# The experts' base projection as seven block products in place of eight, and a layer norm scaled ahead of the split

## The diff under test

The base weights are cut in two halves of outputs (`near` = block m, `far` = block m + 8) and two halves of features. The operand is cut in two halves of tokens and the same halves of features. The four output quarters are then built from seven products of quarters: p1, p2, p7, q6, q3, q5, q4, each for eight m, each of 8 slices instead of 16. Four of the seven (p7, q6, q5, q4) take sums of weight quarters: each of their chunks loads two sources, and VectorE adds them (`weights_vector`). The sums of p7 and q6 are stored to DRAM from ScalarE's queue and read again by q6 and q4. The operands of p7, q6, q3 and q5 are differences of quarters, made by VectorE and split by ScalarE and by VectorE or GpSimd (`parts_*`). In the experts' stage `raw` has six buffers in place of four. Partial results stay in SBUF (`U`, `V`, `last_rc`), and VectorE combines them with each product's bank. The `lora_A` product is cut by features (`la`, `lb`), and the `lora_B` rows ride on p2, q3, x and q4. The layer norm ahead of the experts is now multiplied by its scale (step `g`) before it is split; the scale at the output goes. The column sum for the second half's mean is accumulated while the attention's output is made (`x2sum`).

```diff
-    for h in range(2):
-        out += [("l", h, 0, 0)]
-        out += [("f", h, nb, nb) for nb in range(16)]
+    out += [("la", 0, 0, 0), ("lb", 0, 0, 0)]
+    for kind in ("p1", "p2", "p7", "q6", "q3"):
+        for m in range(8):
+            if m == 4 and kind in ("p7", "q3"):
+                out += [("la" if kind == "p7" else "lb", 1, 0, 0)]
+            out += [(kind, 0, m, m)]
+    for m in range(8):
+        out += [("x", 0, m, m), ("q5", 0, m, m)]
+    out += [("q4", 0, m, m) for m in range(8)]
...
-NCH = [5 if kind == "f" else 4 for kind, _, _, _ in PROJ]
+CHUNKS_OF = {"la": 2, "lb": 2, "p1": 2, "p2": 3, "p7": 2, "q6": 2, "q3": 3, "x": 1, "q5": 2, "q4": 3}
+NCH = [CHUNKS_OF.get(kind, 4) for kind, _, _, _ in PROJ]
...
+TWO = ("p7", "q6", "q5", "q4")
+KEPT = ("p7", "q6")
...
+def raw_slots():
+    cycle = [(N_FFN + j) % 4 for j in range(4)] + [4, 5]
+    out, k = {}, 0
+    for n in range(len(CHUNKS)):
+        for j in range(loads_of(n)):
+            out[n, j] = n % 4 if n < N_FFN else cycle[k % 6]
+            k += n >= N_FFN
+    return out
...
+LN2_AT = {0: ["x0", "t0"], 1: ["x1"], 3: ["x2", "c0"], 4: ["x3"], 5: ["c1"], 7: ["c2"], 8: ["c3"], 9: ["c4"], 10: ["q0"], 11: ["q1"],
+          13: ["q2"], 15: ["q3"], 16: ["t1"], 17: ["v"], 18: ["r"], 19: ["g0"], 20: ["g1"], 21: ["g2"], 23: ["g3"]}
+PARTS_AT = {24: ["n3a0"], 25: ["n3b0"], 26: ["n3a1", "n3h0"], 27: ["n3b1"], 28: ["n2a0", "n3h1"], 30: ["n2a1", "n2h0"],
+            31: ["s1a0"], 32: ["n2h1"], 34: ["s1a1"],
+            45: ["q3a0"], 46: ["q3b0"], 47: ["q3h0"], 48: ["q3a1"], 49: ["q3b1"], 50: ["q3h1"], 52: ["n2l0"], 54: ["n2l1"],
+            62: ["a2h0"], 63: ["a2h1"], 78: ["s1h0"], 79: ["s1h1"], 80: ["s1l0"], 82: ["s1l1"]}
+for _t in range(8):
+    PARTS_AT.setdefault(29 + _t, []).append(f"n3l{_t}")
+    PARTS_AT.setdefault(54 + _t, []).append(f"q3l{_t}")
+    PARTS_AT.setdefault(64 + _t, []).append(f"a2l{_t}")
...
+        if kind == "p1":
+            return [near[:, k0:k0 + 4, :]]
+        if kind == "p2":
+            return [near[:, 8 + k0:12 + k0, :]]
+        if kind == "p7":
+            return [far[:, k0:k0 + 4, :], far[:, 8 + k0:12 + k0, :]]
+        if kind == "q6":
+            return [kept_sums[0][m][:, k0:k0 + 4, :], near[:, k0:k0 + 4, :]]
+        if kind == "q3":
+            return [far[:, 8 + k0:12 + k0, :]]
+        if kind == "q5":
+            return [near[:, k0:k0 + 4, :], far[:, k0:k0 + 4, :]]
+        return [kept_sums[1][m][:, k0:k0 + 4, :], near[:, 8 + k0:12 + k0, :]]
...
+        before, jb = RAW_BEFORE[n, j]
+        if jb:
+            e.wait_ge(w_sum, SUM_NO[before] + 1)
+        else:
+            e.wait_ge(w_lo, before + 1)
+            if before in KEEP_NO:
+                kept_there(e, before)
...
+        for j, src in enumerate(weights_of(*CHUNKS[n])):
+            slot = RAW_OF[n, j]
+            raw_free(e, n, j)
+            if j == 0 and kept_before(n) is not None:
+                kept_there(e, kept_before(n))
+            e.dma_start(raw[slot][:, 0:chunk_rows(n), :], src).then_inc(d_w[slot], 16)
...
+    def weights_vector(e, n):
+        if n >= len(CHUNKS) or loads_of(n) == 1:
+            return
+        a, b = raw[RAW_OF[n, 0]], raw[RAW_OF[n, 1]]
+        weights_landed(e, n, 0)
+        weights_landed(e, n, 1)
+        e.tensor_tensor(a[:, :, :], a[:, :, :], b[:, :, :], ALU.add).then_inc(w_sum, 1)
...
+        e.activation(wh[r][:, 0:nk, :], raw[slot][:, 0:nk, :], ACT.Copy).then_inc(w_hi, 1)
+        if n in KEEP_NO:
+            p, c = CHUNKS[n]
+            kind, _, m, _ = PROJ[p]
+            e.dma_start(kept_sums[0 if kind == "p7" else 1][m][:, 4 * c:4 * c + 4, :], raw[slot][:, :, :]).then_inc(d_keep[slot][0], 16)
...
+        if step == "g" and c < 4:
+            e.wait_ge(l_rstd, i + 1)
+            e.tensor_tensor(four(x, c), four(x, c), bc(Rs[:, :], 4), ALU.mult).then_inc(l_scaled, 1)
...
+        if s[:3] == "n3l":
+            e.wait_ge(a_part, A_NO[f"n3h{t // 4}"] + 1)
+            e.wait_ge(v_part, V_NO[f"n2a{t // 4}"] + 1)
+            e.tensor_tensor(XL_[:, t, :], XF0[:, t, :], XH_[:, t, :].bitcast(F32), ALU.subtract).then_inc(p_part, 1)
...
-                    e.tensor_tensor(ev[s][:, :], bank[:, :], rstd_of(h + 1)[:, :], ALU.mult).then_inc(scaled, 1)
...
+        if kind == "p2":
...
+            e.tensor_tensor(r[:, :], bank[:, :], r[:, :], ALU.add).then_inc(v_step, 1)
+            e.wait_ge(v_step, SUMMED + m + 1)
+            e.scalar_tensor_tensor(r[:, :], U[m][:, :], bbs[:, m:m + 1], r[:, :], ALU.add, ALU.add).then_inc(bank_out, 1)
+        if kind == "p7":
+            e.wait_ge(p1_out, m + 1)
+            e.tensor_tensor(V[m][:, :], bank[:, :], U[m][:, :], ALU.subtract).then_inc(bank_out, 1)
+        if kind == "q6":
+            e.wait_ge(bank_out, BANK_NO[P_OF["p7", 0, m]] + 1)
+            e.tensor_tensor(V[m][:, :], bank[:, :], V[m][:, :], ALU.add)
+            e.tensor_tensor(U[m][:, :], bank[:, :], U[m][:, :], ALU.subtract).then_inc(bank_out, 1)
```

More of the change, by code:

```diff
@@ L19 @@
 FLOOR = [1e-20 * 2.0 ** j for j in range(7)]
+NR = 14
+RING_LOADS = [len(range(i, B * NT, NR)) for i in range(NR)]
 U32 = mybir.dt.uint32
@@ new lines, in loads_of @@
+def loads_of(n):
+    return 2 if kind_of(n) in TWO and chunk_rows(n) == 4 else 1
+def raw_slots():
[6 more added lines that the diff above has]
+    return out
+RAW_OF = raw_slots()
+RAW_NO, RAW_BEFORE, SUM_NO, KEEP_NO = {}, {}, {}, {}
+_seen, _in, _kept = {}, [0] * 6, [0] * 6
+for (_n, _j), _s in RAW_OF.items():
+    RAW_NO[_n, _j], RAW_BEFORE[_n, _j] = _in[_s], _seen.get(_s)
+    _in[_s] += 1
+    _seen[_s] = (_n, _j)
+    if _j == 1:
+        SUM_NO[_n] = len(SUM_NO)
+    if _j == 0 and kind_of(_n) in KEPT:
+        KEEP_NO[_n] = _kept[_s]
+        _kept[_s] += 1
@@ new lines @@
+EXPERTS_AT = {47: ["l0"], 48: ["l1"], 73: ["l2"], 74: ["l3"], 75: ["l4"], 76: ["u"], 78: ["ka"], 79: ["kb"], 81: ["kc"], 82: ["x"],
+              83: ["w"], 84: ["w1"], 85: ["r"], 86: ["r1"]}
+PARTS = [s for k in sorted(PARTS_AT) for s in PARTS_AT[k]]
+BY_POOL = ("n3l", "q3l", "a2l")
+V_NO = {s: k for k, s in enumerate(s for s in PARTS if s[2] != "h" and s[:3] not in BY_POOL)}
+A_NO = {s: k for k, s in enumerate(s for s in PARTS if s[2] == "h")}
+P_NO = {s: k for k, s in enumerate(s for s in PARTS if s[:3] in BY_POOL)}
@@ L108, in place @@
     lay(0, P_WO[0] - 1, [("gate", 0, s) for s in range(36)])
-    for i, empty in enumerate(("- -", "", "- - - - - -")):
-        first = (P_WO[0], P_WO[1], P_OF["l", 0, 0])[i]
-        lay(first, P_END[i], steps("ln", i, empty + LN_PLAN) + (steps("experts", i - 1, "- - " * (i - 1) + EXPERTS_PLAN) if i else []))
+    lay(P_WO[0], P_END[0], steps("ln", 0, "- -" + LN_PLAN))
+    lay(P_WO[1], P_END[1], steps("ln", 1, LN1_PLAN) + steps("experts", 0, EXPERTS_PLAN))
+    for k, (p, c) in enumerate(CHUNKS[N_FFN:]):
+        at[p, c] = [("ln", 2, s) for s in LN2_AT.get(k, [])] + [("parts", 0, s) for s in PARTS_AT.get(k, [])]
+        at[p, c] += [("experts", 1, s) for s in EXPERTS_AT.get(k, [])]
     return at
@@ L211, in build @@
     x2d = nc.dram_tensor("x2d", [128, 2, NT, HT], F32).ap()
+    kept_sums = [nc.dram_tensor(f"kept{i}", [8, 128, 8, 128], F32).ap() for i in range(2)]
     base = (nc.sbuf_base + 63) // 64 * 64
@@ L311, in build @@
     rc = [sb([HT]) for _ in range(2)]
+    ev_off = top[0]
     ev = [sb([HT]) for _ in range(2)]
+    raw += [at(ev_off + 2 * KB * i, [4, 128]) for i in range(2)]
+    U = [at(mask_off + 2 * KB * m, [HT]) for m in range(8)]
+    V = [at(176 * KB + 2 * KB * m, [HT]) for m in range(4)] + [at(qr_off + 2 * KB * m, [HT]) for m in range(4)]
+    x2sum = at(176 * KB, [HT])
+    last_rc = [at(16 * KB + 2 * KB * m, [HT]) for m in range(8)]
     assert top[0] - mask_off >= 64 * KB
@@ L1204, in build @@
     ROWS_A = [6, 8, 10, 10] + [8] * 4
-    PARTS = [2, 2, 2, 4]
-    N_ADDS = [sum(PARTS[:q]) for q in range(5)]
+    PIECES = [2, 2, 2, 4]
+    N_ADDS = [sum(PIECES[:q]) for q in range(5)]
     def gate_buffer(g):
@@ L1280, in pairs_vector @@
                 lo_vector(e, q - 2, 0, 1)
-            for c in range(PARTS[q]):
+            for c in range(PIECES[q]):
                 times_x_vector(e, q, c)
@@ L1393, in chunk_rows @@
-    def chunk_rows(n):
-        return 1 if CHUNKS[n][1] == 4 else 4
+        kind, h, m, nb = PROJ[p]
+        if kind in ("la", "lb"):
+            k0 = (8 if kind == "lb" else 0) + 4 * c
+            return [wl[:, k0:k0 + 4, :]]
+        if P_FFN > p:
+            return [(wo if kind == "o" else wqkv)[nb][:, 4 * c:4 * c + 4, :]]
+        near, far, k0 = wb[m], wb[m + 8], 4 * c
+        if kind == "x" or c == 2:
+            return [(far if kind in ("x", "q3") else near)[:, 16:17, :]]
+        if kind == "p1":
+            return [near[:, k0:k0 + 4, :]]
@@ new lines, in kept_before, with kept_there, raw_free @@
+    def kept_before(n):
+        p, c = CHUNKS[n]
+        kind, _, m, _ = PROJ[p]
```

(160 more changed lines are left out.)

349 lines of the change are left out of this document (222 added, 127 removed).

## The program it belongs to

```python
x = x + xattn(layernorm(x), ctx_4096, ...)      # (16, 64, 2048)
x = x + attn(layernorm(x), wq, wk, wv, wo)
x = x + ffn(layernorm(x), gate_w, base_w, base_b, lora_A, lora_B)

def ffn(x, ...):                                 # x: 1024 tokens x 2048
    gate_logits = einsum('bsd,ed->bse', x, gate_w)
    weights, selected = top_k(gate_logits, 2);  weights = softmax(weights)
    result = einsum('bsd,od->bso', x, base_w) + base_b       # 2048 x 2048
    w_full = sum(one_hot(selected, 8) * weights[..., None], axis=2)
    low = einsum('bsd,erd->ebsr', x, lora_A)                 # 8 experts, rank 16
    return result + 2.0 * einsum('ebsr,eor,bse->bso', low, lora_B, w_full)
```

## The kernel as it stood

| what | before |
|---|---|
| median of three runs | 2185.38 us |
| profiled execution, span | 2183.2 us |
| PE busy | 1895.6 us (87%) |
| DVE busy | 1302.3 us (60%) |
| ACT busy | 1126.1 us (52%) |
| POOL busy | 1076.3 us (49%) |
| mean granted TensorE clock | 0.968 |
| DMA traffic in 1570 to 1868 us | 158 GB/s, engines 0.48 busy |
| DMA traffic in 1868 to 2183 us | 131 GB/s, engines 0.40 busy |

### Its profile

How to read it: one execution, slowest core, us unless ns; L and a number is a source line. 1 busy time by engine, 2 the same in 40 slices (tenths; PEclk the granted TensorE clock), 3 DMA queues, 4 the chain that set the end, 5 groups by cost and what they waited for, 6 DMA issues and landing times. The chain is left out here.

```text
span 2183.2 us, 37919 instructions
## 1 busy us (share of the span) xinstructions
PE 1895.6 (87%) x14321; PEld 1532.8 (70%) x14321; DVE 1302.3 (60%) x2085; ACT 1126.1 (52%) x2525; POOL 1076.3 (49%) x927
## 2 busy tenths in 40 slices
PE   4678789777733658999999999999999999999999
PEld 3566667666531257888878888888878888888887
DVE  5999999999999898644435501244445316631111
ACT  7999999999945674333323322232324223322221
POOL 2333344344437406656645556566646445545554
PEclk9999999999976779999999999999999999999999
DMA  9999999999901036422254442222254345334443
GB/s 388 400 394 394 362 356 354 340 346 351 344 32 78 19 87 188 147 86 84 82 178 141 139 140 101 83 88 86 81 197 144 125 161 187 121 129 132 151 145 108
DMA packets 158390, 407.58 MB, mean 187 GB/s; under 512 B 15616, under 2 KB 44544, under 8 KB 156544
## 3 DMA queue, kind: packets, MB, share of 16 engines
q1 hardware_dynamic: 157920, 403.52, 52.4%
q0 software_dynamic: 288, 1.64, 0.2%
HBM read 379.93 MB, written 25.17 MB: 186 GB/s over the span
## 5 line engine op out<-in xcount | busy, mean ns | idle before, releaser
L1417 POOL TENSOR_TENSOR t<-t,t 128x512 fp32r<-128x512 f32 (+1 forms) x488 | 656.0, 1357 | 654.1 <-ACT t L1410 582.6
L1974 PE MATMUL ps<-t,t 128*128 128x512 f32 x1856 | 735.0, 396 | 11.1 <-POOL t L1417 5.7
L1976 PE MATMUL ps<-t,t 128*128 128x512 f32 x1856 | 723.9, 390 | 0.0
L1975 PE MATMUL ps<-t,t 128*128 128x512 f32 x1856 | 723.4, 390 | 0.0
L1410 ACT ACTIVATE t<-t 128x512 fp32r<-128x512 f32 (+1 forms) x488 | 293.6, 609 | 693.0 <-PE ps L1976 383.8
L796 PE MATMUL ps<-t,t 128*128 128x128 bf16 (+1 forms) x5889 | 401.1, 221 | 168.0 <-DVE t L479 156.1
L796 PEld LDWEIGHTS ps<-t,t 128*128 128x128 bf16 x5889 | 342.0, 100 | 246.8 <-DVE t L479 218.5
L479 DVE TENSOR_SCALAR t<-t,t 128x1601 bf16<-128x1601 f32 x453 | 465.8, 1054 | 4.9 <-PE ps L796 0.3
L708 ACT ACTIVATE t<-t,t 128x1601 int8<-128x1601 f32 x256 | 419.1, 1637 | 7.9 <-DVE t L638 7.8
L1974 PEld LDWEIGHTS ps<-t,t 128*128 128x128 f32 x1856 | 348.8, 188 | 89.7 <-POOL t L1417 9.5
L1976 PEld LDWEIGHTS ps<-t,t 128*128 128x128 f32 x1856 | 348.7, 188 | 73.9
(11 more groups left out here) (238 smaller groups left out, 1794.0 us busy)
## 6 DMA issues: line engine op xcount, KB each, us to landing
t<-ctxT SPq DMA_DIRECT2D x256, 800.5 KB, 6.8
t<-wqkv SPq DMA_DIRECT2D x192, 256.0 KB, 3.1
t<-wo SPq DMA_DIRECT2D x128, 256.0 KB, 4.5
t<-wb SPq DMA_DIRECT2D x128, 256.0 KB, 3.4
t<-xT SPq DMA_DIRECT2D x48, 256.0 KB, 7.1
t<-x1d SPq DMA_DIRECT2D x32, 256.0 KB, 4.8
x2d<-t SPq DMA_DIRECT2D x32, 256.0 KB, 2.0
t<-x2d SPq DMA_DIRECT2D x8, 1024.0 KB, 6.3
```

The costliest lines, as they stand in the source:

```text
L1417: e.tensor_tensor(wlo[r][:, 0:nk, :], raw[r][:, 0:nk, :], wh[r][:, 0:nk, :].bitcast(F32), ALU.subtract).then_inc(w_lo, 1)
L1974: e.matmul(bank[:, :], wh[r][:, q, :], xl, start=(kt == 0), stop=False)
L1975: e.matmul(bank[:, :], wlo[r][:, q, :], xh, start=False, stop=False)
L1976: m = e.matmul(bank[:, :], wh[r][:, q, :], xh, start=False, stop=(c == NCH[p] - 1 and q == nk - 1))
```

## Timing with the edit

Run time went up by 1.1%.

The changed kernel takes 2209.1 us (median of 4 runs, 2208.42 to 2209.25) beside 2185.41 us for the kernel before (4 runs as well, 2184.95 to 2187.72). The ratio is 1.0106, with a 95% interval of 1.0092 to 1.0121.

A forecast was written before the change was run, and what follows sets the result against it. The prediction took TensorE to set the time where the change acts: 2185.4 - 43.6 (removed matmuls) + 3 (stored chunks) + 5 (low and operand parts) = 2149.8 us. It predicted 2150 us, between 2141 and 2170 us.

The forecast's parts named there:

- The saving: Experts' base matmuls: 192 of 1536 go at 0.227 us each, 43.6 us of TensorE work on the path setting the end.
- what is added lies beside TensorE: Experts' stage: the summed loads, stored sums and new low parts run on other engines and queues, which have room.
- allowance for new waits: Added to the time after the saving: 3 us for stored chunks, 5 us for GpSimd low parts and VectorE operand parts.
- 3 us for the 32 chunks whose sum is stored again: p7 and q6: a raw buffer's turn of 7.7 to 8.5 us nearly balances 8.2 us of TensorE; 0.1 us allowed per chunk.
- 5 us for new low parts on GpSimd and operand parts on VectorE: Experts' products: 24 low parts of about 1.45 us nearly fill GpSimd, behind TensorE in p2; 5 us covers these and VectorE waits.
- way to the slow side: Raw buffers' turn stretches under doubled traffic; 64 summed chunks wait 0.75 us each, giving back 48 us: 2190 us; slower outcome 0.05.

## Looking back

### Why the prediction was wrong

**The saving was right.** The forecast took 192 matmuls off the path at 0.227 us each, 43.6 us. They went, and where TensorE was fed it ran at that pace: p1 took 43.8 us for 43.6 us of work. With most of the waits removed, by the five edits named below, the kernel took 2156.8 us beside 2186.1 us for the kernel before.

**The failed step was "what is added lies beside TensorE", with its allowance for new waits: 8 us stood in the sum, and 64 us came back** (55.2 us in the experts' stage, 8.5 us in the attention's output before it)**.** The 8 us were 3 us for the 32 chunks whose sum is stored again, and 5 us for new low parts on GpSimd and operand parts on VectorE. The forecast read from the old trace that VectorE, ScalarE, GpSimd and the DMA queue had room, and looked at the new work as busy time on each. Even after the change they are busy for only 50 to 65% of the span. The time was lost in the order in which each works through its program: an engine that stands at one wait holds everything behind it. The largest single loss shows it outright. Moving the stores of q5 behind the next product's weight loads in the sync engine's program, with every load, sum and multiply as it was, brought the kernel from 2209.1 us (ratio 1.0106) to 2190.3 us (ratio 1.0016), and that stretch from 68.8 to 53.0 us for 49.0 us of TensorE work.

**Main cause.** New work stands in in-order queues that already carry the weight loads, their splits, the outputs and the stores, and TensorE's weights wait behind it. A product of 8 slices takes TensorE 5.4 us where one of 16 took 10.9 us, so outputs and stores come twice as often, and the lead of three chunks (8.2 us, or 6.1 us with a single-tile chunk among them, as before the change) now spans a product or more in place of less than one. Each stretch below is one kind of product, or o, the attention's output of the second half of the tokens; "lost" is its time beyond its matmuls at 0.227 us, for o beyond its time before the change. The run with five edits, named below, has q5's stores later, p2 in tiles of its own, the gate steps later, p2's VectorE differences at a quarter, and the first half's multiplication by the scale left out; it took 2156.8 us.

- *x and q5, 19.8 us lost.* A loop of two queues, in which TensorE has no part, sets the pace. The sync engine waits for VectorE to write q5's result, stores it, and only then sends the next four loads; VectorE stands at the sums of these loads before it takes the next result, 3.9 us after TensorE has finished it. A turn takes 9.3 us a product (two stores 0.87, loads and sums 7.2, outputs 1.2) for 6.1 us of work. It takes both halves: with the stores later 53.0 us, with one load in place of two, no sum, and the stores where they were 51.8 us.
- *p2, 14.9 us lost.* Eight VectorE differences of 2.3 to 3.4 us, and the last scaling steps, stand before and between the outputs. ScalarE waits for them with the weights' high parts behind. With these differences at a quarter of their size the stretch took 55.1 us in place of 63.9, and 49.8 in the run with five edits. Tiles of p2's own, alone, gave 62.1 us. How the last 5.3 us divide was not measured. GpSimd's 24 new low parts were whole in all these runs, so at 49.8 us for 49.0 us of work they cost at most 0.8 us there.
- *q3, 11.4 us lost.* 5.9 us of it is one wait of TensorE for the gates, which VectorE reached late; with the last of those steps three chunks later, q5's stores later and p2 in tiles of its own, the stretch took 59.8 us in place of 65.9. Each of the two other edits alone left it at 65.8 and 64.6 us. What holds the rest was not traced.
- *o, 8.5 us lost.* The scale ahead of the split puts four VectorE passes (12.3 us) before the first half's operands are ready, and the gate logits wait 5.9 us. With the scale left out (in the run with five edits) the stretch took 174.8 us, as before the change; the other edits, in runs without this one, left it at 183.4 to 183.9 us.
- *p7 and q6, 10.7 us lost.* Here the doubled loads, with their sums and stores, do cost by themselves: with one load each and neither sum nor store 52.7 and 47.8 us in place of 57.3 and 53.3. The forecast gave 3 us for this. It took the store of a sum as 2.1 us and the sum as 0.7 us, and they measured 3.6 us and 0.97 us. In q6, 2.4 us is one wait of the gate logits for a low part on GpSimd.

**What the forecast had named.** Its way to the slow side, 2190 us, was that the six buffers' turn stretches under doubled traffic and all 64 summed chunks wait. The doubled loads are one half of the largest loss and most of the loss in p7 and q6, and the buffers are not what binds in x and q5, where four loads go out in 1.95 us once the store has left. With single loads the kernel took 2176.2 us (ratio 0.9956), but q4, with the same doubled loads, lost only 0.7 us, and with its stores later x/q5 ran at 53.0 us with 271 GB/s flowing. The forecast's 5 us for operand parts counted GpSimd's low parts; the part on VectorE was the long one. The multiplication by the scale, ahead of the experts' first products, stood in no term.

**The clock took its share.** After its longest waits TensorE came back at half speed: in x and q5 the granted clock was 0.90 of full speed on average, and 1.00 with the stores later. In the changed kernel all eight steps of 2.8 us or more from 1600 us on were followed by such matmuls, and none of the shorter ones; it does not follow each time, as with q5's stores later a step of 2.9 us was not. The timeline of the changed kernel after one of q5's waits:

```profile
2109.82 0.79 PE L2371 MATMUL ps<-t,t 128*128 128x512 f32 x1 [2.84 <-POOL t L1566]
2110.41 0.63 PE L2372 MATMUL ps<-t,t 128*128 128x512 f32 x1
2110.83 0.63 PE L2373 MATMUL ps<-t,t 128*128 128x512 f32 x1
2111.26 0.63 PE L2371 MATMUL ps<-t,t 128*128 128x512 f32 x1
```

Starts are 0.43 us apart in place of 0.227: 1.2 GHz in place of 2.4. From 1600 us on 63 steps were like that, 12.6 us in all, and none in the run with five edits. The Trainium skill ("TensorE: Matmul & The Clock Gate", section "Wait — 56ns, not 53.3ns?") gives 426.7 ns between starts of 512 columns at the lower level, and the trace agrees. It gives 215.7 ns at the upper one, where this kernel's three passes show 227 ns; the measurement decides. The forecast had nothing for it: a long wait is paid once as idle time and, after most of them, again as slow matmuls.

**Left open:** why the code ahead of the change took 4.6 us longer in the profile; and what holds x and q5 at 53.0 us, for 49.0 us of TensorE work, with the stores later.

### What to carry to other kernels

When a change makes the units of work on the bounding engine shorter, do not ask only how busy the feeding engines are. Walk each in-order queue and ask what it stands at and how many microseconds of the bounding engine's work are loaded by then; a store or a late helper result ahead of the next load is the first suspect, and moving it is a test of a few lines. Then look for a loop between two queues: here store, load, sum and output waited for one another in a circle of 9.3 us, and cutting it at either place freed TensorE. The Trainium skill ("DMA: Bandwidth & Descriptors", section "Rules for kernel authors") advises to issue a DMA early and to wait for it late; here a wait for something else sat in front of the issue, and the trace showed what that costs (15.8 us).

### What the runs showed of the hardware beyond that

- DMA issues on the sync engine's queue follow each other after 0.49 us (four in 1.95 us). Five weight loads, one residual load and two stores are 3.8 us of issuing (2111.53 to 2115.30 us) in a product of 6.1 us of TensorE work.
- The same operation took longer in places where VectorE and GpSimd worked at the same time. From 1600 us on, the low part of 128x512 took 1.26 to 1.30 us on GpSimd in the 45 cases with nothing on VectorE beside it, and up to 3.35 us beside VectorE's work. VectorE's passes of 128x2048 took 2.28 us in the five cases with nothing on GpSimd beside them, and up to 3.40 us beside its work. Many that overlapped were not slower, and no run separates the cause. From GpSimd's and VectorE's timelines of the changed kernel:

```profile
1877.37 2.68 POOL L1566 TENSOR_TENSOR t<-t,t 128x512 fp32r<-128x512 f32 x1 [2.79 <-ACT t L1555]
...
2127.09 1.26 POOL L1566 TENSOR_TENSOR t<-t,t 128x512 fp32r<-128x512 f32 x1 [4.61 <-ACT t L1555]
```

```profile
1876.64 2.28 DVE L1908 TENSOR_TENSOR t<-t 128x2048 f32<-128x2048 f32 x1
...
1880.52 3.37 DVE L1908 TENSOR_TENSOR t<-t 128x2048 f32<-128x2048 f32 x1
```
